# A graph network on one core: order of the second normalization, and the front joined over the preparation and the first projection

**Trace summary.** One profiled execution on the slowest core, in us unless ns is written; L12 is line 12 of the kernel. 1 busy time (PEld: TensorE's weight loads), 2 busy tenths in 40 slices (PEclk: granted clock), 3 DMA queues, 4 the chain that ended last, 5 costly groups with the idle time before them and its releaser, 6 DMA issues. The chain is left out here.

```text
span 2527.2 us, 44088 instructions
## 1 busy us (share of the span) xinstructions
PE 1874.0 (74%) x8957; PEld 1222.0 (48%) x8958; DVE 1600.8 (63%) x5139; ACT 465.3 (18%) x1855; POOL 1671.1 (66%) x1759
## 2 busy tenths in 40 slices
PE   3675762666767766461998988995299999999986
PEld 2335761444444443451333333333178778778852
DVE  6478996777777776683555555555455555555556
ACT  2300002555555554000000000001100000000024
POOL 3317776777777776776777777777476666666632
PEclk9755555878777789555555556557699999999999
DMA  8997851333333331880333333331355555555523
GB/s 239 324 339 159 162 115 28 106 105 106 106 105 105 106 104 48 215 223 14 105 105 105 104 105 104 106 104 55 112 181 181 179 198 187 170 192 198 165 86 114
DMA packets 154311, 351.51 MB, mean 139 GB/s; under 512 B 40021, under 2 KB 60685, under 8 KB 150912
## 3 DMA queue, kind: packets, MB, share of 16 engines
q1 hardware_dynamic: 77520, 181.09, 24.0%
q0 software_dynamic: 73536, 166.29, 23.0%
q10 hardware_dynamic: 3154, 3.20, 0.6%
HBM read 283.63 MB, written 66.82 MB: 139 GB/s over the span
## 5 line engine op out<-in xcount | busy, mean ns | idle before, releaser
L1024 POOL DMA_INDIRECT ag_rowb<-z_tab,ag_ixb x832 | 790.3, 950 | 269.1 <-issue 225.1
L1128 DVE TENSOR_TENSOR acc<-acc,bank 125x261 f32 (+2 forms) x1248 | 526.7, 422 | 477.1 <-PE bank L1176 433.5
L1176 PE MATMUL bank<-ag_rowb,ag_selb 128*125 128x257 f32 (+1 forms) x1664 | 706.7, 523 | 99.9 <-DVE ag_selb L1108 41.9
L1176 PEld LDWEIGHTS bank<-ag_rowb,ag_selb 128*125 128x125 f32 x1664 | 350.3, 241 | 438.1 <-DVE ag_selb L1108 276.9
L1024 POOL DMA_INDIRECT ag_rowb<-h_tab,ag_ixb x416 | 400.0, 961 | 194.9 <-issue 109.5
L1434 POOL DMA_INDIRECT back<-stage_bw,stage_bp x392 | 401.9, 1025 | 132.4 <-issue 120.8
L1846 PE MATMUL bank<-hb,block_in 125*125 125x257 f32 (+1 forms) x1450 | 374.8, 381 | 46.3 <-DMA block_in<-back 46.3
L1180 PE MATMUL bank<-ag_scl,ag_selb 128*125 128x261 f32 x832 | 294.5, 509 | 52.3 <-ACT ag_scl L1044 21.1
L1846 PEld LDWEIGHTS bank<-hb,block_in 125*125 125x125 f32 (+1 forms) x1450 | 272.1, 188 | 91.2 <-DMA block_in<-back 46.7
L1180 PEld LDWEIGHTS bank<-ag_scl,ag_selb 128*125 128x125 f32 x832 | 194.5, 251 | 133.5 <-DVE ag_selb L1111 69.0
L875 PE MATMUL bank<-s_part,es_sel_o 125*128 125x100 bf16 (+1 forms) x2496 | 154.6, 233 | 129.5 <-DVE es_e L857 48.9
(11 more groups left out here) (301 smaller groups left out, 1625.7 us busy)
## 6 DMA issues: line engine op xcount, KB each, us to landing
back<-zero SPq DMA_DIRECT2D x25, 1812.5 KB, 23.5
block_in<-back SPq DMA_DIRECT2D x25, 1812.5 KB, 8.9
es_rows_l<-row_local SPq DMA_DIRECT2D x104, 256.0 KB
es_rows_o<-row_other SPq DMA_DIRECT2D x104, 256.0 KB
ag_rowb<-z_tab,ag_ixb POOLq DMA_INDIRECT x832, 2.7
ag_rowb<-h_tab,ag_ixb POOLq DMA_INDIRECT x416, 2.8
back<-stage_bw,stage_bp POOLq DMA_INDIRECT x392
gate_tab<-base_res SPq DMA_DIRECT2D x25, 250.0 KB
```

The costliest lines, as they stand in the source:

```text
L1024: nc.gpsimd.indirect_dma_start(rows[:, k % RB, 0:D], None, table, bass.IndirectOffsetOnAxis(ap=ix[:, k:k + 1], axis=0)).then_inc(s_rows[k ...
L1128: nc.vector.tensor_tensor(o, o, bank[k % BANKS][0:TN, 0:W], ALU.add).then_inc(s_added, 1)
L1176: nc.tensor.matmul(o[:, 0:W], sel[:, k % RING, :], rows[:, k, 0:W], start=True, stop=True).then_inc(s_product, 1)
```

**Starting point.**

- median of 3 runs: 2535.26 us (2532.61 to 2537.13)
- profiled execution: time, span: 2529.51 us, 2527.2 us
- busy: PE, DVE, POOL, ACT: 74%, 63%, 66%, 18%
- clearing transfers of `back`: 25 of 1812.5 KB
- issue of `x` load in the preparation: from 10.30 us, on the ScalarE queue
- store of `z_tab`, issue; VectorE's last work ahead of the fence; first work behind it: 165.00 to 186.52; 181.53; 193.76 us
- first aggregation: length, mean granted clock: 665 us, 0.76
- rebuild of the edges' records done on VectorE: about 12 us

**Reference program.**

```python
N, E, D = 3125, 50000, 256
def reference(x, src, dst, edge_weight, edge_weight_n2, W1, a1, W2, a2, gamma, beta, W_in, b_in, W_out, b_out, W_x2i, b_x2i, W_h2h):
    h = maximum(layernorm(x), 0)
    # two attention layers (4 heads, then 1): z = h W; softmax over the edges of a node of leaky(es[src] + ed[dst]);
    # the weighted sum of z[src] into dst; elu between them
    x = x + attention(h, W1, a1, W2, a2, src, dst)
    h = maximum(layernorm(x), 0)
    # gated layer: normalization over the nodes, sums over the edges in both directions, a gate
    h = (h - mean(h, axis=0)) * rsqrt(var(h, axis=0) + 1e-5) * gamma + beta
    a_in = segment_sum((h @ W_in + b_in)[src] * iw[:, None], dst)
    a_out = segment_sum((h @ W_out + b_out)[dst] * ow[:, None], src)
    xi = concat(a_in, a_out) @ W_x2i + b_x2i
    hh = h @ W_h2h
    gate, new = sigmoid(xi_i + hh_i), tanh(xi_n + hh_n)
    return x + new + gate * (h - new)
```

**Patch.** In the preparation, the loads of the attention weights move from the SyncE queue behind the edges to the ScalarE queue ahead of everything, and the SyncE queue issues, behind the store of the records, 4 of the 25 clearing transfers, from a wider zero tile. In the front, 21 clearing transfers remain; the store of `z_tab` goes to the ScalarE queue and is waited for only at the end of the stage. GpSimd's chain is split: the keys, then the fetch of the items' rows, then the cells. TensorE turns the keys amid the projection, after its fourth double turn, so that VectorE has them before the projection ends; VectorE and TensorE do the cells after the match. In the stage of the second normalization, the folding of the weights moves behind the sums over nodes on TensorE and behind the other work on ScalarE, ScalarE normalizes one tile of each five by itself, and each store of `h_tab` is cut by partitions into three, two of them on the ScalarE queue.

```diff
...
-    with turns_of(eng, turns, chain, ways * per) as i:
+
+    def turn(i):
         for k in range(ways):
             for step, lead in steps:
                 step(i * ways + (k + lead), (k + lead) % ways, i + (k + lead) // ways)
+
+    if amid is None:
+        with turns_of(eng, turns, chain, ways * per) as i:
+            turn(i)
+    else:
+        at, between = amid
+        with eng.Fori(0, at) as i:
+            turn(i)
+        between()
+        with eng.Fori(at, turns) as i:
+            turn(i)
     for m in range(ways * turns, count):
         plain(m)
...
+        first_scope = ExitStack()
+        zero = sb("zero", [128, NB * TN], F32, first_scope)
+        FIRST_ZEROS = 4
+        s_zero = nc.alloc_semaphore(name="back_zero")
+
+        def clear_back(sp, first, last):
+            for k in range(first, last):
+                sp.dma_start(back[k * (128 * NB * TN):(k + 1) * (128 * NB * TN), :].rearrange("(p r) o -> p (r o)", p=128),
+                             zero[:]).then_inc(s_zero, 16)
+
...
-                    with nc.allow_non_contiguous_dma(reason="a few hundred words"):
-                        for i, (W, a, heads) in enumerate(((W1.rearrange("h o i -> (h o) i"), a1, HEADS),
-                                                           (W2, a2.rearrange("(o n) -> o n", o=1), 1))):
-                            sp.dma_start(w_nat[i][:], W.rearrange("(k p) i -> p k i", p=128)).then_inc(s_w, 16)
-                            hid = D // heads
-                            for half in range(2):
-                                for h in range(heads):
-                                    for k in range(KD):
-                                        lo, hi = max(h * hid, k * 128), min((h + 1) * hid, (k + 1) * 128)
-                                        if lo < hi:
-                                            sp.dma_start(a_blk[i][lo - k * 128:hi - k * 128, k, half * heads + h:half * heads + h + 1],
-                                                         a[h:h + 1, half * hid + lo - h * hid:half * hid + hi - h * hid].rearrange("o n -> n o")).then_inc(s_w, 16)
-                                    sp.wait_ge(s_recd, 1)
+                    sp.wait_ge(s_recd, 1)
                     sp.dma_start(rec_dst.rearrange("(p j) f -> p j f", p=128), rec_d[:]).then_inc(s_rd, 16)
+                    sp.wait_ge(s_blank, 1)
+                    clear_back(sp, 0, FIRST_ZEROS)
                     sp.wait_ge(s_rd, 16)
...
                 @block.scalar
                 def _(act):
+                    act.wait_ge(s_clear, 1)
+                    with nc.allow_non_contiguous_dma(reason="a few hundred words"):
+                        for i, (W, a, heads) in enumerate(((W1.rearrange("h o i -> (h o) i"), a1, HEADS),
+                                                           (W2, a2.rearrange("(o n) -> o n", o=1), 1))):
+                            nc.scalar.dma_start(w_nat[i][:], W.rearrange("(k p) i -> p k i", p=128)).then_inc(s_w, 16)
+                            hid = D // heads
+                            for half in range(2):
+                                for h in range(heads):
+                                    for k in range(KD):
+                                        lo, hi = max(h * hid, k * 128), min((h + 1) * hid, (k + 1) * 128)
+                                        if lo < hi:
+                                            nc.scalar.dma_start(a_blk[i][lo - k * 128:hi - k * 128, k, half * heads + h:half * heads + h + 1],
+                                                         a[h:h + 1, half * hid + lo - h * hid:half * hid + hi - h * hid].rearrange("o n -> n o")).then_inc(s_w, 16)
                     act.wait_ge(s_in, 240)
                     for lo, hi in ((0, 112), (112, TN)):
                         nc.scalar.dma_start(x_sb[lo:hi], x.rearrange("(t p) d -> p t d", p=TN)[lo:hi]).then_inc(s_x, 16)
...
+            if keep is not None:
+                @block.scalar
+                def _(act):
+                    store(act, flow)
+
+                return flow
+
             @block.sync
             def _(sp):
-                if keep is not None:
-                    store(sp, flow)
-                    return
                 for b in range(2):
                     sp.sem_inc(s_stored[b], 16)
 
...
-            def store(sp, flow):
-                sp.wait_ge(flow.s_taken, NT + 2)
+            def store(act, flow):
+                act.wait_ge(flow.s_taken, NT + 2)
                 for lo, hi in ((0, 112), (112, TN)):
-                    sp.dma_start(table.rearrange("(t p) d -> p t d", p=TN)[lo:hi],
-                                 keep[lo:hi, :].rearrange("p (t d) -> p t d", d=D)).then_inc(flow.s_stored[0], 16)
-                sp.wait_ge(flow.s_stored[0], 32)
+                    nc.scalar.dma_start(table.rearrange("(t p) d -> p t d", p=TN)[lo:hi],
+                                        keep[lo:hi, :].rearrange("p (t d) -> p t d", d=D)).then_inc(flow.s_stored[0], 16)
             return store
 
         def split_tables(block, name, heads):
...
-            def all_vector(self, dve, ready):
+            def all_vector(self, dve):
                 for s in range(self.last - self.first):
                     dve.wait_ge(self.s_rows, s + 1)
                     if s >= 2:
...
+            def cells_v(dve):
+                dve.wait_ge(s_tr2, 1)
+                nc.vector.tensor_copy(cell[:].rearrange("e (i q) -> e q i", q=4),
+                                      bank[1][:, 0:EC].rearrange("e (q i) -> e q i", q=4)).then_inc(s_ev, 1)
+                dve.wait_ge(s_ev, 2)
+
+            def by_part(t, b):
+                for q in range(4):
+                    nc.tensor.transpose(bank[b][:, q * BP:(q + 1) * BP], t[:, q, :], ident[0:BP, 0:BP])
+
             def tensor(pe):
-                def by_part(t, b):
-                    for q in range(4):
-                        nc.tensor.transpose(bank[b][:, q * BP:(q + 1) * BP], t[:, q, :], ident[0:BP, 0:BP])
-
+                pe.wait_ge(s_keys, 1)
+                by_part(chunks(bk), 1)
+                by_part(f[:, :, :, 3], 3)
+                pe.drain().then_inc(s_tr, 1)
+
+            def cells_t(pe):
+                pe.wait_ge(s_ev, 1)
                 pe.wait_ge(s_pre, 1)
-                by_part(chunks(bk), 0)
-                by_part(f[:, :, :, 3], 1)
-                by_part(chunks(ba), 2)
-                pe.drain().then_inc(s_tr, 1)
+                by_part(chunks(ba), 1)
+                pe.drain().then_inc(s_tr2, 1)
+
+            def taken(pe):
                 pe.wait_ge(s_ev, 2)
 
-            return firsts_out, vector, tensor
+            return keys, cells, firsts_out, vector, cells_v, tensor, cells_t, taken
...
-            zero = sb("zero", [128, NB * TN // 5], F32, scope)
-            held += [s_x, s_w]
+            held += [s_x, s_w, s_zero]
             with nc.Block() as block:
-                s_norm, s_zero, s_blank, s_cells, s_wt = (sem(k) for k in ("norm", "back_zero", "blank", "cells", "w_trans"))
+                s_norm, s_cells, s_wt = (sem(k) for k in ("norm", "cells", "w_trans"))
 
                 @block.sync
                 def _(sp):
-                    sp.wait_ge(s_blank, 1)
-                    for k in range(NT):
-                        sp.dma_start(back[k * (128 * NB * TN):(k + 1) * (128 * NB * TN), :].rearrange("(p a r) o -> p a (r o)", p=128, a=5),
-                                     zero[:].unsqueeze(1).to_broadcast([128, 5, NB * TN // 5])).then_inc(s_zero, 16)
-
-                @block.gpsimd
-                def _(pool):
-                    nc.gpsimd.memset(zero[:], 0.0).then_inc(s_blank, 1)
+                    clear_back(sp, FIRST_ZEROS, NT)
 
                 @block.tensor
                 def _(pe):
...
-                firsts_out, cells_v, cells_t = back_cells(block, scope)
+                keys, cells, firsts_out, keys_v, cells_v, keys_t, cells_t, cells_taken = back_cells(block, scope)
                 early = Matches("bm1", 0, EARLY)
                 early.place()
                 kept = acc[0:TN, 0:NT * D]
                 with ExitStack() as inner:
                     flow = project(block, inner, "pr1", 1, w_aug[0], None, D + 2 * HEADS, ACT.Copy, attention_finish(HEADS),
-                            whole_store(z_tab, kept), act_ahead=norm_step, keep=kept)
-                    items_close, items_turn = items(block, inner, "id", rec_dst, cnt_d, it_d)
+                                   whole_store(z_tab, kept), act_ahead=norm_step, keep=kept, amid=(4, keys_t))
+                    find, split, close, fetch, spread_rows, turn = items(block, inner, "id", rec_dst, cnt_d, it_d)
 
                     @block.vector
                     def _(dve):
+                        find(dve)
+                        keys_v(dve)
+                        split(dve)
+                        early.all_vector(dve)
                         cells_v(dve)
-                        early.all_vector(dve, s_cells)
```

(123 more changed lines are left out.)

**Effect.** The kernel needs nearly the same time, 0.37% less.

| | before | after |
|---|---|---|
| median of 12 runs | 2536.87 us (2528.64 to 2540.88) | 2525.56 us (2519.36 to 2538.85) |
| ratio, 95% interval | | 0.9963 (0.9947 to 0.9979) |
| profiled execution: time, span | 2529.51, 2527.2 us | 2526.37, 2524.1 us |

The change made the kernel 0.37% faster, 9.4 us at the median of before. That is well under the 24 us forecast, and the median lies just above the range of 2500 to 2524 us. One execution is profiled of each kernel, and executions spread over 12 us and more; so stage lengths carry more than the 3.1 us by which the two spans differ.

A forecast was written before the change was run, and what follows sets the result against it. The prediction took barrier-closed stages as the bound: transfers and GpSimd in the front, GpSimd's last scatter in the second normalization. Savings of 12 + 12 us gave 2535 - 24 = 2511 us, range 2500 to 2524 us.

The forecast's parts named there:

- Second normalization: Stage of the second normalization: VectorE's square-root wait goes, h_tab stores end before GpSimd's last scatter, which bounds the loads; 12 us saved.
- The front, moved clears: Front: four clearing transfers, 7.25 MB or 21 us, move into the preparation; after spill-back and z_tab, GpSimd starts 9 us earlier.
- The front, bytes set the end: Front: the transfers run at 340 GB/s with DMA share 1.02, so bytes set when GpSimd's scatter can start.
- softmax over 20 us earlier and GpSimd 3 us ahead: Front: softmax, freed from z_tab, gains over 20 us; GpSimd, about 3 us ahead before, ends the stage; about 12 us saved.
- TensorE's clock as the way to the slower side: First aggregation, 665 us: a lower granted clock could lose some 30 us, giving 2541 us; slower by over 0.2%, chance 0.04.

**Why the prediction named the right side and the wrong size.**

**The main cause.** The change gains 11 to 14 us in the stage of the second normalization and gives 4 to 9 us of it back in the front, where the load of `x` starves beside the clearing transfers moved into the preparation. `x` was issued at 11.9 us (10.3 before the change) but landed at 84.85 us, while the statistics had started at 36 us before the change. With the four early transfers taken out, all else kept, the kernel took 2505.05 us (0.9873 of before) against 2525.56 us (0.9963); with them kept but held back until `x` had landed, 2505.84 us. So the overlap with `x` costs 23 to 24 us by these ratios, more than the front lost in all: without it the front gains.

**How it starves.** The clearing packets had grown from 2,900 to 14,500 bytes with the wider zero tile; those of `x` are 1,024. The two queues were served packet for packet: from 20 to 32 us 427 packets of the clears' queue and 424 of the queue of `x`, 4.72 and 0.43 MB. With the small packets put back alone it was 1,130 and 1,138 packets, 3.55 and 1.17 MB, and `x` landed at 41.1 us. By 35.5 us some 5.5 of the 7.4 MB of the four early transfers had passed; the 21 of the front followed on the same queue, so the large packets stayed beside `x` until it had landed and took 24.6 of the 29.4 MB moved by then. Before the change `x` was in flight without any clears, which began at 35.33 us. The Trainium skill, DMA: Bandwidth & Descriptors, section Queues, rings and completion order, says that each engine takes its queue rows in turn at the granularity of packets. The traces agree: equal counts, 11 times the bytes in packets of 14,500 bytes, 3 times in packets of 2,900.

**Second normalization: right in its total, with two terms missed that cancelled.** I forecast 12 us: the wait of VectorE for the square root goes, the stores of `h_tab` end before GpSimd, and GpSimd's scatter then bounds the stage. The stage went from 109.2 to 97.75 us, the wait from 12.09 to 0.44 us, and the block loads now follow GpSimd's last scatter. Alone, this part measured 0.9946 of before, 13.7 us. But I allowed about 2 us for the scatter's last packets; from its end (1811.54 us) to the loads (1818.77) it took 7.2 us. So the loads were issued 91.8 us after the start of the stage instead of 97.6, only 5.8 us earlier. Most of the rest came from a term that I had not counted: the two loads took 5.73 us to issue before and 0.81 us now. That 12 us came out was luck in this respect.

**The front, moved clears: the step that failed.** I wrote that the preparation had room for about 4 MB at 340 GB/s, and that only the overflow would have to be paid. That counted bytes and left out whose bytes give way. The room was there; but `x`, which the next stage needs first, was in flight in it on another queue, and it paid the whole. I forecast GpSimd's scatter 9 us earlier; it began at 192.0 instead of 183.3 us, 8.7 later, and the first aggregation came 8.7 us later with it (431.35 and 422.69). With the early clears gone it began at 168.5 us.

**The front, bytes set the end: wrong after the change.** I took 340 GB/s as a property of the transfers. It was one of their packets of 2,900 bytes: with 14,500 the engines moved 425 GB/s, and with the small ones put back 330 to 376. In the changed kernel GpSimd waited for the match on VectorE (28.21 us of idle time, ended by it) and no longer for the clears. The Trainium skill, DMA: Bandwidth & Descriptors, section Where 436 GB/s comes from, puts the ceiling of the fabric at 435 GB/s and says that between HBM and SBUF a limit of about 358 binds instead. The 425 GB/s here, held in three windows of 25 to 28 us, the last of them (105 to 133 us) with neither the load of `x` nor the store of `z_tab` in it and so 11.0 of 11.9 MB writes of the zero tile from SBUF to HBM, do not agree with that limit for a kernel on one core, and the measurement decides.

**The front, softmax over 20 us earlier and GpSimd 3 us ahead: the 3 us were never there.** I took the softmax for what ended the front, with GpSimd's scatter some 3 us ahead of it, landing counted at about 2 us. In all six kernels profiled here (the kernel before, the changed one and the four variants) the first aggregation began 8.2 us after the start of GpSimd's last scatter, 7.2 us after its end: before the change at 422.69 us, when the softmax's last operation had ended at 420.8. So GpSimd ended the front already, and an earlier softmax could give nothing. In the changed kernel it was not earlier either, since everything ahead of it waited for `x`: 424.4 us against 420.8. With the early clears gone it ended at 397.1 us, over 20 us earlier as forecast; the first aggregation began at 406.6 us, 16 us before that of the kernel before, because the scatter had begun 15 us earlier.

**TensorE's clock as the way to the slower side: it did not come about.** The first aggregation took 664 us at a granted clock of 0.76 in the changed kernel and 663 at 0.76 before. The clock did move in the front. In the changed kernel the match followed the projection within a microsecond and ran at 1.00, the higher of the two levels, 2.4 GHz; its 46 steps took 53 us (136.4 to 189.1). With the early clears gone TensorE stood idle for 5.45 us ahead of the match, until GpSimd had the cells, the clock was 0.67 over that stretch and then 0.50, 1.2 GHz, and the same steps took 68 us (93.7 to 161.6). So part of what the late `x` cost came back by a match 15 us shorter. It did not need so late an `x`: with the small packets put back, `x` landed at 41.1 us, TensorE had no idle stretch of 1 us ahead of the match, and it ran at 1.00 up to 145 us.

**What stays open.** Whether the front after the change is slower than before by 4 or by 9 us: the intervals overlap, and the profiled executions of one front differ by 4.4 us. And why the clears' rate falls to about 150 GB/s for some 8 us in the front, before the change (104 to 112 us) as well as with the early clears gone (113 to 121 us): both times GpSimd waits for two small stores of its item table, and nothing was tried with them.

**What to carry to other kernels.**

Before a large transfer is moved into a stretch with free bandwidth, ask which load in flight there is needed next and compare the packet sizes of the two queues: a load in 1,024-byte packets beside a stream of 14,500-byte ones got about a ninth of the bytes and came 49 us late (84.85 us, where the work on it had begun at 36). Larger packets raised the rate of the stream (340 to 425 GB/s here), and since the queues are served packet for packet they push its neighbours aside; put them behind the load that matters. A semaphore wait that puts them there can itself hold up a barrier: here the barrier at the end of the preparation came 3 us and the next statistics 6 us later, and dropping the early transfers did as well. And count what an engine's last transfers take to land before another engine is called the last of a stage: here 7.2 us, which made GpSimd the last where I had put the softmax.

**What the runs showed of the hardware that was not expected.**

- Two queues on the same DMA engines were served packet for packet, whatever the sizes: 427 packets, most of them of 14,500 bytes, beside 424 of 1,024 bytes in 12 us, and 1,130, most of them of 2,900 bytes, beside 1,138 in the same stretch with the small packets.
- Writes of one zero tile from SBUF to HBM went at 425 GB/s in packets of 14,500 bytes, and at 330 to 376 GB/s in packets of 2,900 bytes, both with a DMA share of 1.01 or more; a full share says nothing of the rate. Nor does it in the 8 us in which the rate fell to 153 and 135 GB/s at shares of 1.05 and 1.11.
- From the end of GpSimd's last indirect scatter to the first work that waited for it took 7.2 us: in the front of all six kernels, and in the second normalization of the changed one.
- TensorE's granted clock stayed at 1.00 through the whole match when it followed matmuls without a gap, and was 0.50 through it after an idle stretch of 5.45 us ahead of it. With the clears held behind `x` an idle stretch of 2.19 us was followed by 0.50 too, reached within some 4 us.
